# Attention values contracted once per head over four column quarters, with unfolded denominators

**Profiler page.** How to read it: one execution, slowest core, us unless ns; L and a number is a source line. 1 busy time by engine, 2 the same in 40 slices (tenths; PEclk the granted TensorE clock), 3 DMA queues, 4 the chain that set the end, 5 groups by cost and what they waited for, 6 DMA issues and landing times.

```text
span 111.6 us, 2289 instructions; the slowest of 8 cores (110.3 to 111.6 us)
## 1 busy us (share of the span) xinstructions
PE 103.4 (93%) x847; PEld 71.5 (64%) x847; DVE 68.1 (61%) x159; ACT 56.3 (50%) x88; POOL 66.6 (60%) x77
## 2 busy tenths in 40 slices
PE   6989999999999999999999999999999999986920
PEld 2344457875957768594967768596676886542920
DVE  5203789479498484897698496767827014755442
ACT  3245493763456474365457456545735855921400
POOL 2028359549897766767679875967667697002020
PEclk9999999999999999999999999999999999999995
DMA  2899810010000000000000000000000000000001
GB/s 61 157 343 297 286 36 0 5 32 0 0 0 6 0 0 0 9 0 3 3 0 0 6 0 0 0 6 0 0 6 0 0 0 0 6 0 0 0 3 47
DMA packets 2095, 3.66 MB, mean 33 GB/s; under 512 B 257, under 2 KB 1123, under 8 KB 2084
## 3 DMA queue, kind: packets, MB, share of 16 engines
q1 hardware_dynamic: 1896, 3.21, 9.4%
q10 hardware_dynamic: 188, 0.30, 1.3%
HBM read 3.14 MB, written 0.13 MB: 29 GB/s over the span
## 4 chain that ended last, share of the span: by engine, by line
PE 79%; issue 7%; DMA 5%; DVE 4%; POOLq 1%; POOL 1%; SPq 0%; ACT 0%; DVEq 0%
PE score L708 16%; PE mscore L676 15%; PE ctx_ps L722 14%; PE score L709 14%; PE ctx_ps L717 7%; DMA xT_sb<-in_xT 5%; PE score L629 3%; PE misc L768 3%; DVE mx_part L446 2%; PE ctx_ps L650 2%; PE misc L636 2%; PE misc L683 1%; PE score L643 1%; POOLq L82 1%; POOL rstd L341 1%
## 5 line engine op out<-in xcount | busy, mean ns | idle before, releaser
L446 DVE TENSOR_REDUCE mx_part<-mscore 128x1 f32<-128x512 f32 x64 | 41.1, 684 | 18.5 <-PE mscore L676 18.1
L322 POOL TENSOR_TENSOR p_half<-p_f 128x512 f32<-128x512 f32 x30 | 39.7, 1324 | 15.0 <-ACT p_f L414 10.8
L414 ACT ACTIVATE p_f<-score 128x1024 f32<-128x1024 f32 x32 | 32.8, 1026 | 16.6 <-PE score L709 16.6
L708 PE MATMUL score<-q_hl,k_hi 128*128 128x256 f32 x128 | 34.0, 297 | 0.0
L709 PE MATMUL score<-q_hm,k_lo 65*128 65x256 f32 x128 | 32.2, 283 | 0.0
L708 PEld LDWEIGHTS score<-q_hl,k_hi 128*128 128x128 f32 x128 | 24.3, 190 | 3.7 <-issue 2.5
L709 PEld LDWEIGHTS score<-q_hm,k_lo 65*128 65x128 f32 x128 | 24.3, 190 | 0.4
L676 PE MATMUL mscore<-k_hi,q_hh 128*128 128x512 f32 x64 | 23.6, 427 | 0.5
L717 PE MATMUL ctx_ps<-p_f,vals 128*32 128x256 f32 x256 | 24.1, 384 | 0.0
L722 PE MATMUL ctx_ps<-p_half,ones 128*1 128x256 f32 x64 | 16.4, 378 | 0.0
L676 PEld LDWEIGHTS mscore<-k_hi,q_hh 128*128 128x128 f32 x64 | 10.9, 190 | 5.5 <-issue 4.4
(11 more groups left out here) (109 smaller groups left out, 106.8 us busy)
## 6 DMA issues: line engine op xcount, KB each, us to landing
xT_sb<-in_xT SPq DMA_DIRECT2D x4, 256.0 KB, 6.5
vw_sb<-in_vw SPq DMA_DIRECT2D x1, 900.0 KB, 9.1
wint<-in_ffw SPq DMA_DIRECT2D x1, 576.0 KB, 11.2
qw_sb<-in_qw ACTq DMA_DIRECT2D x1, 264.0 KB, 3.2
resid<-in_x SPq DMA_DIRECT2D x1, 128.0 KB, 9.7
out<-resid SPq DMA_DIRECT2D x2, 64.0 KB, 1.6
wq_parts<-wq_lo SPq DMA_DIRECT2D x1, 82.5 KB
latw_sb<-in_latw SPq DMA_DIRECT2D x1, 81.5 KB, 3.0
```

The lines of the kernel that those rows point to most:

```text
L322: nc.gpsimd.tensor_tensor(p_half[g % 4][:, :], p_f[g % NP][:, 0:2 * T], p_f[g % NP][:, 2 * T:4 * T], ALU.add).then_inc(half_ok, 1)
L414: nc.scalar.activation(p_f[g % NP][:, :], score[g % 2][:, :], ACT.Exp, scale=SCALE).then_inc(pf_ok, 1)
L446: nc.vector.reduce_max(mx_part[:, hd * TT + t, c:c + 1], bank(4 + n % 2), AX.X).then_inc(piece_max, 1)
L708: nc.tensor.matmul(o, k_hi2[:, kt], q_hl[:, head_cols(hd)], start=True, stop=False)
```

**Old kernel.**

| what | value |
|---|---|
| median of 3 runs | 113.53 us (113.32 to 113.74) |
| the profiled execution | 113.41 us |
| its span, slowest core | 111.6 us |
| TensorE matmul busy | 103.4 us (93%) |
| VectorE / ScalarE / GpSimd busy | 68.1 / 56.3 / 66.6 us |
| TensorE's share of the chain that ended last | 79% |
| maxima of the pieces on VectorE | 64 of 684 ns |
| halves / folds on GpSimd | 30 of 1324 ns / 15 of 757 ns |

**Computes.**

```python
q = jnp.concatenate([q_c, q_r], axis=-1)          # q_c from a latent of 32, k_c and v_c from another
k = jnp.concatenate([k_c, k_r], axis=-1)
scores = jnp.einsum('bhsd,bhtd->bhst', q, k) * scale
attn = jax.nn.softmax(scores, axis=-1)
o = jnp.einsum('bhst,bhtd->bhsd', attn, v_c)
x = _layernorm(x + o.reshape(...) @ W_O + b_O)    # v_c = c_kv @ W_UV + b_UV
h = jax.nn.silu(x @ wg.T) * (x @ wu.T)
x = _layernorm(x + h @ wd.T)
```

**Modification.**

- The values of a head are contracted in one block per head, one head later, and they go over all four column quarters (`VG` = 4). The result has 128 rows.
- The sums come from `p_half` without folds: eight products of 32 columns of ones, in two rounds over the four quarters, into the second half of the same PSUM bank. Each of the 32 rows of a quarter holds the same sum, so the projection of the denominator is a product with a column of 1/32.
- The projection has two products of 128 columns and two of one column.
- The bias of the values through the output weights, with the output's own bias, is computed by nine products (`output_bias`) in the first head, and GpSimd adds it to the residual.
- `p_f` and `p_half` have eight buffers; ScalarE writes `q_hl`'s upper part for later heads where GpSimd did.

```diff
-    VG = 3
-    SUM = VG * R
-    CR = SUM + 1
+    VG = P // R
-    NP = 6
+    NP, NF = 8, 8
...
-            for g in range(NG - 2):
-                add_halves(g)
-                if g % 2:
-                    fold(g)
-                if queries_in(g) is not None:
-                    queries_hi(queries_in(g))
+                if g == STEPS:
+                    biased_rows()
...
+                if hd >= Q_EARLY:
+                    nc.scalar.copy(q_hl[0:FEAT, head_cols(hd)], query_ps(hd)[0:FEAT, :]).then_inc(qhi_late, 1)
...
+                act.wait_ge(ones_ok, hd + 1)
+                nc.scalar.copy(ctx_sb[:, hd, :], ctx_ps[:, :]).then_inc(ctx_ok, 1)
...
+            def output_bias(parts):
+                for n in parts:
+                    weights = bv_sb[:, n:n + 1] if n < HEADS else ones[:, 0:1]
+                    row = wo_sb[:, n, :] if n < HEADS else bo_sb
+                    last = nc.tensor.matmul(bias_out, weights.to_broadcast([P, P]), row,
+                                            start=(n == 0), stop=(n == HEADS), skip_group_check=True)
...
+            def sum_of(g, n):
+                s = STEP[g][1]
+                return nc.tensor.matmul(sums_ps(STEP[g][0])[s * R:(s + 1) * R, :], ones[:, :],
+                                        p_half[g % NF][:, n * T:(n + 1) * T], start=(n == 0), stop=(n == 1), skip_group_check=True)
+            def contract(hd):
+                if hd:
+                    pe.wait_ge(ctx_ok, hd)
+                pe.wait_ge(pf_ok, (hd + 1) * STEPS)
+                for s in range(STEPS):
+                    for a in range(A):
+                        last = keys_times_values(hd * STEPS + s, a)
+                last.then_inc(pv_ok, 1)
+                pe.wait_ge(half_ok, (hd + 1) * STEPS)
+                for n in range(2):
+                    for s in range(STEPS):
+                        last = sum_of(hd * STEPS + s, n)
+                last.then_inc(ones_ok, 1)
+            def last_contract():
+                pe.wait_ge(ctx_ok, HEADS - 1)
+                for g in range(NG - STEPS, NG):
+                    pe.wait_ge(pf_ok, g + 1)
+                    for a in range(A):
+                        last = keys_times_values(g, a)
+                last.then_inc(pv_ok, 1)
...
             def project_context(hd):
                 pe.wait_ge(ctx_ok, hd + 1)
-                pe.wait_ge(sum_out, hd + 1)
                 for t in range(TT):
-                    nc.tensor.matmul(outp(hd, t), ctx_sb[:, hd, t * P:(t + 1) * P], wvo[:, hd, :],
+                    nc.tensor.matmul(outp(hd, t)[:, 0:D], ctx_sb[:, hd, t * P:(t + 1) * P], wvo[:, hd, :],
+                                     start=True, stop=True)
+                if hd == HEADS - 1:
+                    pe.wait_ge(sum_out, 1)
+                for t in range(TT):
+                    nc.tensor.matmul(outp(hd, t)[:, D:OC], ctx_sb[:, hd, T + t * P:T + (t + 1) * P], per_row[:, :],
                                      start=True, stop=True).then_inc(outp_ok, 1)
...
+                first = s == 1
...
+                if g == 1:
+                    pe.wait_ge(wvo_ok, 2)
+                    output_bias(range(5))
+                if first:
+                    for n in pieces_at[g]:
+                        piece(n)
                 if g and g + 1 < NG:
                     scores(g + 1)
...
+                if g == 2:
+                    output_bias(range(5, HEADS + 1))
+                if not first:
+                    for n in pieces_at[g][PRE[3] if g == 0 else 0:]:
+                        piece(n)
                 if s == PROJECT_STEP and hd > 1:
...
                     project_context(hd - 2)
+                if s == PROJECT_STEP and hd:
...
+                    contract(hd - 1)
-            last_sums()
+            pe.wait_ge(added, (HEADS - 2) * TT)
+            project_context(HEADS - 2)
+            last_contract()
             project_context(HEADS - 1)
```

More of the change, by code:

```diff
@@ L14, with attention_ffn @@
 CORES = 8
-def attention_ffn(nc, x, xT, latw, qw, wqr, vw, bo, ffw, out):
+def attention_ffn(nc, x, xT, latw, qw, wqr, vw, ffw, out):
     P = 128
@@ L52, in attention_ffn @@
     EPS = 1e-5
-    NP = 6
-    ADDS, SLOTS = 6, 2
+    NP, NF = 8, 8
     WARM_START, WARM_ROW, WARM_NORM = 11, 1, 11
@@ L103, in attention_ffn @@
         resid = sb("resid", [P, TT, D])
-        bo_sb = sb("bo_sb", [P, D])
         latw_sb = sb("latw_sb", list(latw.shape))
@@ L109, in attention_ffn @@
         vw_sb = sb("vw_sb", list(vw.shape))
-        uv2_sb, wo_sb = views(vw_sb, (HEADS, CR), (HEADS, D))
+        uv_sb, bv_sb, wo_sb, bo_sb = views(vw_sb, (HEADS, R), (HEADS,), (HEADS, D), (D,))
         wint = sb("wint", [P, 2 * H + HT * D], I32)
@@ L127, in attention_ffn @@
         vals = sb("vals", [P, KT, R])
-        ones = sb("ones", [P, 1])
+        ones = sb("ones", [P, R])
+        per_row = sb("per_row", [P, 1])
         cq = sb("cq", [RB, T])
@@ L140, in attention_ffn @@
         q_hm = sb("q_hm", [FEAT + 1, HEADS * T], F32R)
-        wvo = sb("wvo", [CR, HEADS, OC])
+        wvo = sb("wvo", [P, HEADS, D])
+        bias_sb = sb("bias_sb", [P, D])
         mx_part = sb("mx_part", [P, TILES, NC])
@@ L147, in attention_ffn @@
         p_f = [sb(f"p_f{n}", [P, 2 * CH]) for n in range(NP)]
-        p_half = [sb(f"p_half{n}", [P, 2 * T]) for n in range(4)]
-        p_fold = [sb(f"p_fold{n}", [P, T]) for n in range(2)]
-        ctx_sb = sb("ctx_sb", [CR, HEADS, T])
+        p_half = [sb(f"p_half{n}", [P, 2 * T]) for n in range(NF)]
+        ctx_sb = sb("ctx_sb", [P, HEADS, 2 * T])
         rden = sb("rden", [P, TILES])
@@ L181, in attention_ffn @@
             sem(n) for n in ("q_ps", "qhh_ok", "qhi_ok", "qlo_ok", "qhm_ok", "qhm_pool"))
-        wqr_ok = sem("wqr_ok")
+        wqr_ok, qhi_late = sem("wqr_ok"), sem("qhi_late")
         wvo_ps, wvo_ok = sem("wvo_ps"), sem("wvo_ok")
@@ L188, in attention_ffn @@
         score_ok, pf_ok, pv_ok = sem("score_ok"), sem("pf_ok"), sem("pv_ok")
-        half_ok, fold_ok, last_half, last_fold, ones_ok, sum_out = (
-            sem(n) for n in ("half_ok", "fold_ok", "last_half", "last_fold", "ones_ok", "sum_out"))
+        half_ok, last_half, ones_ok, sum_out = (
+            sem(n) for n in ("half_ok", "last_half", "ones_ok", "sum_out"))
+        bias_ps, bias_ok, bias_sum = sem("bias_ps"), sem("bias_ok"), sem("bias_sum")
         ctx_ok, outp_ok, den_ok, added = sem("ctx_ok"), sem("outp_ok"), sem("den_ok"), sem("added")
@@ L229, in outp, with sums_ps @@
             return bank(t)[:, 0:OC] if hd == HEADS - 1 else misc[:, t * 2 * P:t * 2 * P + OC]
+        def sums_ps(hd):
+            return bank(5)[:, 0:T] if hd == HEADS - 1 else ctx_ps[:, T:2 * T]
+        bias_out = ctx_ps[:, 0:D]
         CONST_ALL = 4
@@ L241, in _ @@
             sp.dma_start(wint[:, :], ffw).then_inc(in_ffn, 16)
-            sp.dma_start(bo_sb[:, :], bo.partition_broadcast(P)).then_inc(in_res, 16)
             sp.wait_ge(cqhi_ok, 1)
@@ L272, in keys_lo, with biased_rows @@
                                         ALU.subtract).then_inc(klo_ok, 1)
+            def biased_rows():
+                pool.wait_ge(in_res, 16)
+                pool.wait_ge(bias_ok, 1)
+                nc.gpsimd.tensor_tensor(resid[:, :, :], resid[:, :, :],
+                                        bias_sb[:, :].unsqueeze(1).to_broadcast([P, TT, D]), ALU.add).then_inc(resid_ok, 1)
             def queries_hi(hd):
@@ L309, in _ @@
                 queries_main(hd)
-            pool.wait_ge(in_res, 32)
-            nc.gpsimd.tensor_tensor(resid[:, :, :], resid[:, :, :],
-                                    bo_sb[:, :].unsqueeze(1).to_broadcast([P, TT, D]), ALU.add).then_inc(resid_ok, 1)
             def add_halves(g):
-                if g >= 4:
-                    pool.wait_ge(ones_ok, (g - 4) // 2 + 1)
+                if g >= NF:
+                    pool.wait_ge(ones_ok, (g - NF) // STEPS + 1)
                 pool.wait_ge(pf_ok, g + 1)
-                nc.gpsimd.tensor_tensor(p_half[g % 4][:, :], p_f[g % NP][:, 0:2 * T], p_f[g % NP][:, 2 * T:4 * T],
+                nc.gpsimd.tensor_tensor(p_half[g % NF][:, :], p_f[g % NP][:, 0:2 * T], p_f[g % NP][:, 2 * T:4 * T],
                                         ALU.add).then_inc(half_ok, 1)
[L325 to L329, removed]
             for g in range(NG - 2):
                 add_halves(g)
-                if g % 2:
-                    fold(g)
-                if queries_in(g) is not None:
-                    queries_hi(queries_in(g))
+                if g == STEPS:
+                    biased_rows()
             for n in range(2):
@@ L384, in output_weights @@
                 act.wait_ge(wvo_ps, n + 1)
-                nc.scalar.copy(wvo[:, n * HEADS // 2:(n + 1) * HEADS // 2, 0:D],
-                               ctx_ps[0:CR, :].rearrange("p (h d) -> p h d", h=HEADS // 2)).then_inc(wvo_ok, 1)
+                nc.scalar.copy(wvo[:, n * HEADS // 2:(n + 1) * HEADS // 2, :],
```

(102 more changed lines are left out.)

**After the run.** The kernel now needs 4.1% more time.

The changed kernel takes 118.09 us (median of 4 runs, 118.01 to 118.31) where the kernel before takes 113.45 us: 4.1% slower, ratio 1.0408 with a 95% interval of 1.0383 to 1.0434. The profiled execution's span went from 111.6 to 116.2 us. The prediction was 114.2 us; the time lies outside its range of 112.4 to 115.8. One of four executions of the kernel without one-column products, further down, took 121.43 us, with a granted clock of 0.947 on one core where the others show 0.98 or more; comparisons leave such slow executions out.

What follows compares the result with a forecast made beforehand. TensorE's instruction stream was taken to bound the stretch from 20 to 95 us. The terms -2 +2.1 +2 +0.5 -1.5 -0.3 were summed to about +0.7 us, giving 114.2 us, 8 in 10 between 112.4 and 115.8.

Steps and rivals of the forecast that it cites:

- one-column products: In each head's projection: two one-column products with full 128-column weight loads, 0.3 us a head, 2.1 us in TensorE's stream.
- the saving: Middle heads' contraction: one block of six rounds saves one entry and exit, about 0.25 us a head, near 2 us.
- one block a head for two: Middle heads' contraction: one entry and exit fewer per head, near 2 us less in all.
- the projections' other products: In each head's projection: the four existing records take 0.36 us; no change in them was priced.
- output bias: Nine full-width products, 18 records, where VectorE's maxima already set part of the pace: 1.8 to 2.1 us, summed as +2.
- waits for maxima and others: Steps without contraction: VectorE's maxima and weight conversion hold TensorE some 0.5 us; scattered waits between blocks give back perhaps 0.3.
- the end, behind the scores of step 30: Half a head's values move behind the last scores and fill a wait there: about 1.5 us back.
- its way to the other side: One-column products nearly free, bias filling first-head time VectorE sets anyway: 112.3 us; faster by over 0.5% got chance 0.27.

**Why the prediction was wrong.**

The prediction said that TensorE's stream sets the time, that contracting a head's values in one block in place of two saves 2 us, and that new products cost 4.1 us, with small corrections; +0.7 us in all, 0.8 as its terms add up. Measured were +4.6 us. The engine was right. The main cause of the slowdown is the one-column products: leaving them out in the first seven heads brought the time from 118.09 to 115.45 us, 2.64 of the 4.64 us. The miss is more than that one term. The step that failed by most is the saving: 2 us were forecast, 0.77 stand in the stream, and the projections and pieces took more than that back:

| term, us | forecast | distances in TensorE's stream | the kernel with it left out |
|---|---|---|---|
| one block a head for two | -2 | -0.77 | no run |
| one-column products | +2.1 | +2.61, six heads | 2.64 less, seven heads |
| the projections' other products | 0 | +0.80 | no run |
| output bias | +2 | +1.94 | 0.36 less, eight of nine products |
| waits for maxima and others | +0.5 - 0.3 | +0.99 | 0.64 less, by moving the conversion |
| the end, behind the scores of step 30 | -1.5 | -1.1 | no run |

The distances add up to 4.5 of the 4.6 us.

**The saving of 0.25 us a head by one block in place of two: it is there in part, and it is eaten.** Values and sums shortened from 19.86 to 19.09 us for seven heads, 0.11 us a head, and a middle head's scores by 0.10 us. But even without the one-column products a middle head lasts 10.00 us, where it lasted 9.75 before: the projection takes 0.25 us more and the pieces 0.20 us more. The pieces took 2.41 us a head in place of 2.21; of the 0.38 us by which the pair ahead of the projection is late in the changed kernel, about half is the wait for VectorE's maxima. With two blocks a head VectorE caught up twice; with one it has four pairs of maxima with only one block to catch up in. That reading comes from the trace. The prediction knew of this wait and gave it 0.5 us in all, next to 0.3 us that it gave back.

**The one-column products: priced at 0.3 us a head, they take 0.43.** The prediction had 2.1 us, and leaving them out gave 2.64. With 64 columns in place of one the kernel took 118.24 us, and the weight loads kept their pace of 0.11 us. So it is not the columns that are paid but the load of 128 columns of sums as weights, four records at 0.108 us. The better guess stood in the timeline before the change: eight records of the folded weights, with nearly as wide a load, took 0.79 us, 0.1 us each.

**The projection's other products: taken as unchanged, their distances grew by 0.8 us up to the scores of step 30 of 32.** Their four records took 0.36 us when scores followed and take 0.45 to 0.52 now; with the one-column products left out, 0.54 to 0.61 with the block right behind. Not all of that is new. About 0.08 us of each projection stood in the first score behind it before, 0.20 us for 0.12. One way into the column quarters had been counted as saved, but the one that remains is paid here, about 0.1 us.

**The output bias: priced rightly at 2 us in the stream (1.94), and booked in full on the path.** With one bias product in place of nine the kernel took 117.73 us, only 0.36 less. The first head had lost both of its contractions, which stood where VectorE's maxima and its weight conversion hold TensorE up; whether the bias or idle time fills that place makes little difference. The prediction named this as its way to the other side, that VectorE sets this time anyway, but took the bias as free there. It is not free: what left these steps is paid later. Moving the conversion alone to the time of TensorE's first block gave 0.64 us back in the whole kernel (117.45 us), and 1.0 us with the one-column products and eight of nine bias products left out.

**The end: 1.5 us back forecast, 1.1 us measured** from the scores of step 30 to the last reciprocals (7.94 to 6.84 us). Half a head's values do fill the wait for the last exponentials there.

That the forecast had the right side owes something to luck. With the bias at the 0.36 us that it proved to be worth and the other terms as they were, the sum would have been about 0.8 us faster.

With the one-column products and eight of nine bias products left out and the conversion moved, the kernel took 114.30 us, 0.9 us above the kernel before (its profiled execution, the fastest of six, 0.5 us). So the regrouped contraction gained nothing here, even without what was added for it. By its trace there is 1.35 us more up to step 30 in the projections and 1.3 us more in the pieces, 0.9 of that in the first head, where they wait for VectorE's maxima at the place of the contractions. The folded weights and the one bias product that is left take 0.14 us more each. Against that stand 0.8 us less for values and sums and 1.45 less from step 30 to the last reciprocals. That is read from the trace only; no run took these apart.

In the kernel before, GpSimd's folds cost TensorE little: the profile shows no wait of TensorE for a fold, and the denominators came as a 129th column and a single row of the product that the projection computed anyway. The change paid for GpSimd's freedom with weight loads on the engine that sets the time.

**What to carry to other kernels.**

Price a narrow product by its weight load, not by its columns: with 128 columns of 32-bit weights each record took 0.108 us here with one column passed and 0.122 us with 64. A column that rides along in a product that is there already, as the 129th did in a projection of 0.36 us, is the cheaper place by these numbers; no run here put the changed kernel's sums back there. And before a stage's work on the limiting engine is moved elsewhere, look which other engine's work it was covering: here that work did not move along, and TensorE waited for it: leaving out eight of nine bias products, 1.8 us of the stream, gave 0.36 us, and moving VectorE's conversion under a block gave 0.64 us.

**What the runs showed of the hardware that was not expected.**

The conversion of the weights on VectorE (128x1152, one instruction) took 1.56 us in the kernel before, 0.98 in the changed kernel, 1.65 with both sets of added products left out and 0.76 when it was moved behind the maxima. What differs is how it meets GpSimd's addition of halves. Where the addition had begun first, the conversion ended 0.62 us after the addition's end, whether it had started 0.26 us (30.73 behind 30.47) or 0.93 us after the addition's start; that held on all eight cores. Where the conversion began first (34.14 us), the addition that followed at 34.18 us took 1.86 us in place of 1.28. So by these traces the one that came second did not get on until the first was done. The Trainium skill, page "GPSIMD Engine Reference", section "Specifications", lists GpSimd's SBUF interfaces as shared with VectorE, with contention where a VectorE instruction is in a mode with two ports or has two SBUF inputs. The traces show such contention, at 0.6 to 0.9 us an overlap; which mode the conversion ran in, no row shows.

Going from products of 128 columns to the quarters of 32 costs about 0.1 us each way: a projection took 0.61 us with the block right behind it against 0.52 with the one-column products between, and a pair of pieces 0.57 us right behind the block in place of 0.47. The Trainium skill, page "TensorEngine Tiling (Array Packing)", section "Key Properties", says that a change of the tiling mode drains TensorE; the trace shows this price.
